# A mixture-of-experts block: one gate per pair, plain writes of both choices, and a first mixer pass that sums them

**Profile.** The page is one execution under the profiler, slowest core; times in us unless marked ns, Lnnn a source line. Parts: engine busy times, 40 slices in busy tenths (PEclk is TensorE's granted clock), DMA queues, the critical chain, the costliest instruction groups (busy, mean ns, idle before and its releaser), DMA issues.

```text
span 1026.4 us, 20394 instructions
## 1 busy us (share of the span) xinstructions
PE 914.3 (89%) x5386; PEld 780.3 (76%) x5390; DVE 591.1 (58%) x1447; ACT 340.2 (33%) x699; POOL 607.3 (59%) x549
## 2 busy tenths in 40 slices
PE   7658899999999899976997994699999999999995
PEld 7647787878878788864774773478888888888884
DVE  3765565556656565546766875855555555555552
ACT  5743342333423333311327531023322332233221
POOL 3415666767667677734305760167777777777673
PEclk9969999999999999998999995699999999999999
DMA  9576547365363654323212548133344333433332
GB/s 315 195 264 187 150 89 195 77 168 160 79 188 73 179 131 95 49 32 103 63 41 86 186 156 347 45 71 77 53 74 77 56 72 53 79 76 52 52 50 30
DMA packets 78275, 116.06 MB, mean 113 GB/s; under 512 B 12048, under 2 KB 61072, under 8 KB 77904
## 3 DMA queue, kind: packets, MB, share of 16 engines
q0 software_dynamic: 31808, 37.83, 23.1%
q1 hardware_dynamic: 32896, 51.92, 14.8%
q10 hardware_dynamic: 13520, 25.70, 7.3%
HBM read 70.99 MB, written 48.63 MB: 117 GB/s over the span
## 4 chain that ended last, share of the span: by engine, by line
PE 60%; DVE 11%; issue 8%; POOL 6%; ACT 5%; DMA 4%; ACTq 3%; SPq 2%; POOLq 0%; another core or an unknown queue 0%; DVEq 0%
PE bank L1412 32%; PE bank L1435 16%; PE bank L1421 5%; PE bank L1404 3%; POOL seq L466 2%; PE bank L1533 2%; DVE work L834 2%; DMA xg<-xn_rows,idx_i 1%; SPq L306 1%; DVE sg L1078 1%; ACTq L648 1%; DVE bnst L822 1%; ACTq L646 1%; DVE w_lo L1143 1%; ACT sg L657 1%
## 5 line engine op out<-in xcount | busy, mean ns | idle before, releaser
L1078 DVE TENSOR_TENSOR sg<-sg,bank 128x512 f32<-128x512 f32 x142 | 97.7, 688 | 309.0 <-ACT sg L657 256.9
L1412 PE MATMUL bank<-w_hi,xt_hi 128*128 x568 | 241.3, 425 | 25.3 <-DVE xt_lo L1067 19.0
L1412 PE MATMUL bank<-w_hi,xt_lo 128*128 x568 | 224.6, 395 | 0.0
L1412 PE MATMUL bank<-w_lo,xt_hi 128*128 x568 | 222.8, 392 | 0.0
L649 ACT ACTIVATE yb<-bank,gates_in 128x256 f32<-128x256 f32 x142 | 67.4, 475 | 454.1 <-issue 234.0
L477 POOL DMA_INDIRECT xg<-xn_rows,idx_i x142 | 142.6, 1004 | 98.4 <-DVE idx_i L921 55.8
L481 POOL DMA_INDIRECT gates_in<-gate_rows,idx_g x142 | 138.6, 976 | 55.3 <-issue 42.3
L1435 PE MATMUL bank<-w_hi,ft_hi 128*128 x568 | 160.0, 282 | 7.7 <-ACT yb L649 7.7
L490 POOL DMA_INDIRECT x_rows<-yb,idx_i x71 | 116.5, 1641 | 82.5 <-ACT yb L649 30.5
L1435 PE MATMUL bank<-w_hi,ft_lo 128*128 x568 | 160.5, 283 | 0.0
L1435 PE MATMUL bank<-w_lo,ft_hi 128*128 x568 | 159.0, 280 | 0.0
(11 more groups left out here) (250 smaller groups left out, 1251.5 us busy)
## 6 DMA issues: line engine op xcount, KB each, us to landing
xn_rows<-work SPq DMA_DIRECT2D x16, 512.0 KB, 3.0
w_lo_rows<-w_lo ACTq DMA_DIRECT2D x16, 512.0 KB
w_lo<-w_lo_rows SPq DMA_DIRECT2D x16, 512.0 KB
work<-x_rows SPq DMA_DIRECT2D x16, 512.0 KB, 3.8
w_lo<-w_lo_rows SPq DMA_DIRECT2D x2, 4096.0 KB, 17.5
x_all<-x SPq DMA_DIRECT2D x8, 512.0 KB, 9.3
w_lo_rows<-in_sb ACTq DMA_DIRECT2D x16, 256.0 KB
out_rows<-seq SPq DMA_DIRECT2D x8, 512.0 KB, 3.3
```

The lines of the kernel that those rows point to most:

```text
L1078: nc.vector.tensor_tensor(sg[p], sg[p], ps_g[p][:], ALU.mult).then_inc(f_step, 1)
L1412: last = nc.tensor.matmul(dst[p][:], xt[p][:, c, :], of(w), start=(c == 0 and n == 0), stop=(c == DC - 1 and n == len(parts) - 1))
```

**Old kernel.**

| stretch of the span, us | what runs there | PE busy | DVE busy | ACT busy | POOL busy | granted clock |
|---|---|---|---|---|---|---|
| 24 to 54 | first router, statistics, normalising | 19.52 | 20.59 | 22.59 | 10.86 | 0.92 |
| 54 to 66 | first router's sorting | 8.96 | 8.76 | 8.43 | 0.51 | 0.64 |
| 66 to 92 | first tiles, gates | 18.02 | 15.10 | 3.24 | 10.89 | 0.87 |
| 92 to 452 | first expert stage | 338.51 | 205.46 | 123.55 | 245.65 | 1.00 |
| 452 to 471 | its end, start of the first pass | 9.12 | 8.62 | 0.95 | 6.25 | 0.82 |
| 471 to 544 | first mixer pass | 67.18 | 48.34 | 19.84 | 18.12 | 0.98 |
| 544 to 625 | second mixer pass | 70.23 | 58.44 | 42.44 | 53.32 | 0.92 |
| 625 to 672 | second router | 25.20 | 35.17 | 3.77 | 8.57 | 0.66 |
| 672 to 1010 | second expert stage | 336.23 | 181.54 | 101.09 | 239.45 | 1.00 |

**Task.**

```python
def ffn(x):                                  # 8 experts, two per row
    gate_scores = softmax(x @ Wg)
    s, idx = top_k(gate_scores, 2)
    s = s / (s.sum(-1) + 1e-8)
    out = (silu(x @ W11[e]) * (x @ W12[e])) @ W2[e]      # for each expert e
    return sum over k of s[k] * out[idx[k]]

def mixer(T):                                # T: 4096 x 256, one sequence
    Tn = T / sqrt(mean(T * T) + 1e-6) * norm_scale
    x, z = split(Tn @ in_w.T + in_b)
    xc = pointwise(depthwise_conv3(x))
    y = (scan_forward(xc) + scan_backward(xc)) * sigmoid(z)
    return T + y @ out_w.T + out_b

x = x + 0.5 * ffn(layernorm(x))
x = x + mixer(layernorm(x))
x = x + 0.5 * ffn(layernorm(x))
```

**Patch.** The gate table holds one number for each pair of row and choice instead of eight for each row, and a gathered gate is used without an expert number. In the first expert stage a result goes with a plain scatter to `y_rows`, which has one half for the first choices and one for the second; x is no longer copied to `x1_rows`. In the first mixer pass x and both halves of y are loaded for each chunk, VectorE adds them, the sum is stored to `x1_rows`, and ScalarE normalises. In the second pass the layernorm and the residual are one scaling on ScalarE, and GpSimd adds the bias alone. In the first router VectorE normalises chunks 0 to 3 and ScalarE chunks 4 to 7, with three buffers instead of two. Two row gathers move ahead of gate gathers.

```diff
-        x1_dram = nc.dram_tensor("x1_rows", [ROWS, D], F32, kind="Internal").ap()
-        gates_dram = nc.dram_tensor("gate_rows", [P * NT, E], F32, kind="Internal").ap()
+        x1_dram = nc.dram_tensor("x1_rows", [L, D], F32, kind="Internal").ap()
+        y_dram = nc.dram_tensor("y_rows", [TOPK * L + ET * P, D], F32, kind="Internal").ap()
+        gates_dram = nc.dram_tensor("gate_rows", [P * NQ, 1], F32, kind="Internal").ap()
...
# SyncE
-            sp.dma_start(x1_dram[0:L, :].rearrange("(p t) d -> p (t d)", p=P), x.rearrange("(p t) d -> p (t d)", p=P)).then_inc(x1_out, 16)
...
-            sp.wait_ge(added, 16 * ET)
+            def load_x1(i, b):
+                sp.dma_start(xin[b], rows(x, i)).then_inc(x_in[b], 16)
+            def load_y(i):
+                for k in range(TOPK):
+                    sp.dma_start(y_in_sb[k].rearrange("p (j d) -> p j d", d=D),
+                                 y_dram[k * L + i * CH:k * L + (i + 1) * CH, :].rearrange("(j p) d -> p j d", p=P)).then_inc(y_in, 16)
+            for p in range(2):
+                sp.wait_ge(y_out[p], 16 * ((ET + 1 - p) // 2))
+            sp.wait_ge(lo_out, 32 * E)
+            load_x1(0, 0)
+            load_y(0)
+            load_x1(1, 1)
+            for i in range(NCH):
+                b = i % 2
+                sp.wait_ge(summed, i + 1)
+                if i + 1 < NCH:
+                    load_y(i + 1)
+                sp.dma_start(rows(x1_dram, i), xin[b]).then_inc(x1_out[b], 16)
+                if i + 2 < NCH:
+                    sp.wait_ge(norm_ready, i + 1)
+                    sp.wait_ge(x1_out[b], 16 * (i // 2 + 1))
+                    load_x1(i + 2, b)
...
# GpSimd
             def residual(i, m, b):
...
-                nc.gpsimd.tensor_tensor(x2[b], xin[b], t_rows[b], ALU.add).then_inc(res_step, 1)
-                pool.wait_ge(res_step, i + 1)
-                nc.gpsimd.tensor_tensor(x2[b], x2[b], outb_sb[:].unsqueeze(1).to_broadcast([P, G, D]), ALU.add).then_inc(res_ready, 1)
+                nc.gpsimd.tensor_tensor(x2[b], t_rows[b], outb_sb[:].unsqueeze(1).to_broadcast([P, G, D]), ALU.add).then_inc(res_ready, 1)
...
                 def scatter(t):
                     pool.wait_ge(ye_ready, t + (base + 1))
...
+                    if r == 0:
+                        nc.gpsimd.indirect_dma_start(y_dram, bass.IndirectOffsetOnAxis(ap=idx_s[:, t:t + 1], axis=0), yb[t % 2], None).then_inc(y_out[t % 2], 16)
+                        return
...
-                for t in range(XG):
+                for t in range(XG + 1):
                     gather(t)
                 pool.wait_ge(gates_out, 16 * (r + 1))
                 for t in range(XG):
                     gather_gates(t)
+                    if t == 1:
+                        gather(XG + 1)
...
# ScalarE
                 def output(t, h, q):
...
-                    both = act.value_load(eid[0:1, bass.ds(t + 2, 1)], min_val=0, max_val=E * E - 1)
-                    j = (both >> (E - 1).bit_length()).with_bounds(min_val=0, max_val=E - 1)
-                    e = act.value_load(order[0:1, bass.ds(j, 1)].bitcast(I32), min_val=0, max_val=E - 1)
-                    nc.scalar.activation(yb[q % 2], ps_u[:, 0:D], ACT.Copy, scale=gates_in[:, bass.ds(e + q * E, 1)]).then_inc(ye_ready, 1)
+                    nc.scalar.activation(yb[q % 2], ps_u[:, 0:D], ACT.Copy, scale=gates_in[:, q:q + 1]).then_inc(ye_ready, 1)
...
+            def norm_x1(i, b):
+                act.wait_ge(rstd_ready, i + (NCH + 1))
+                if not (isinstance(i, int) and i < 2):
+                    act.wait_ge(tr_done, i - 1)
+                for t in range(G):
+                    last = nc.scalar.activation(xn[b][:, t, :], xin[b][:, t, :], ACT.Identity, scale=rstd[:, b, 1, t:t + 1], bias=rstd[:, b, 0, t:t + 1])
+                last.then_inc(norm_ready, 1)
...
             def norm_t(i, m, b, c):
...
                 for t in range(G):
-                    last = nc.scalar.activation(t_rows[b][:, t, :], xin[b][:, t, :], ACT.Identity, bias=x1_mean[:, bass.ds(c * G + t, 1)])
-                last.then_inc(t_step, 1)
-                act.wait_ge(t_step, i + 1)
-                for t in range(G):
-                    last = nc.scalar.activation(t_rows[b][:, t, :], t_rows[b][:, t, :], ACT.Copy, scale=x1_rstd[:, bass.ds(c * G + t, 1)])
+                    at_ = bass.ds(c * G + t, 1)
+                    last = nc.scalar.activation(t_rows[b][:, t, :], xin[b][:, t, :], ACT.Identity, scale=x1_rstd[:, at_], bias=x1_mean[:, at_])
                 last.then_inc(t_ready, 1)
...
             for k in range(NCH):
                 variance_x(k)
-                if k > 0:
-                    apply_x(k - 1, (k - 1) % 2)
-            apply_x(NCH - 1, (NCH - 1) % 2)
+                if k > NCH // 2:
+                    apply_x(k - 1)
...
# VectorE
+            def apply_x(k):
+                dve.wait_ge(rstd_ready, k + 1)
...
+                for t in range(k * G, (k + 1) * G):
+                    last = nc.vector.tensor_scalar(xn_x[k % 3][:, t % G, :], x_all[:, t, :], x1_rstd[:, t:t + 1], x1_mean[:, t:t + 1], ALU.mult, ALU.add)
+                last.then_inc(norm_dve, 1)
...
+                if 3 <= k < 7:
+                    apply_x(k - 3)
...
             def stats_x1(i, m, b):
                 dve.wait_ge(x_in[b], m * 16 + 16)
+                dve.wait_ge(y_in, i * 32 + 32)
+                flat = xin[b].rearrange("p t d -> p (t d)")
+                nc.vector.tensor_tensor(flat, flat, y_in_sb[0], ALU.add).then_inc(half_sum, 1)
+                dve.wait_ge(half_sum, i + 1)
+                nc.vector.tensor_tensor(flat, flat, y_in_sb[1], ALU.add).then_inc(summed, 1)
+                dve.wait_ge(summed, i + 1)
                 ln_stats(i + NCH, b, rows_of(b))
-
-            def norm_x1(i, b):
-                if not (isinstance(i, int) and i < 2):
-                    dve.wait_ge(tr_done, i - 1)
-                ln_apply(i + NCH, b, rows_of(b), 1)
...
```

More of the change, by code:

```diff
@@ L85, in build @@
         in_slot = sb("in_slot", [P, E, E], BF16)
[L86 to L90, removed]
+        ones_of = sb("ones_of", [P, 8])
+        p_plus_1, pad_id, fence, table, edge, a_mask = ones_of[:, 0:1], ones_of[:, 1:2], ones_of[:, 2:3], ones_of[:, 3:4], ones_of[:, 4:6], ones_of[:, 6:7].bitcast(U32)
+        fours = sb("fours", [P, 2, G])
+        stat = sb("stat", [P, ET + 1])
+        x1_mean, x1_rstd = stat[:, 0:NT], stat[:, NT:2 * NT]
+        idx_s = stat[:, 0:ET].bitcast(I32)
+        ln_eps, neg_half = fours[:, 0, :], fours[:, 1, :]
+        gates_in = sb("gates_in", [P, XG])
+        pair_gates = sb("pair_gates", [P, TOPK, NT])
         ssm = sb("ssm", [P, 12])
-        a_mask = sb("a_mask", [P, 1], U32)
         ABAR, BBAR, UB, EXPA, DT, AA, ADT, DEN, RDEN, FRAC, ONE, UALL = range(12)
@@ L202, in build @@
         pad, token = part(6576, ET), part(6647, ET)
+        row_1, in_p, in_t = (part(at, ET).bitcast(I32) for at in (1540, 1850, 1921))
+        pad_rows = part(7097, ET)
         past_end, past_ends = part16(6718, ET + 1, E - 1)[:, 0:ET], part(6718 + 252, ET)
@@ L256, in build @@
         hi11_ready, hi12_ready, lo11_ready, lo12_ready, lo_out, lo_in, xt_step = (sem(n) for n in ("hi11_ready", "hi12_ready", "lo11_ready", "lo12_ready", "lo_out", "lo_in", "xt_step"))
-        x1_out = sem("x1_out")
+        x1_out = [sem(f"x1_out{b}") for b in range(2)]
+        xn_x_out = [sem(f"xn_x_out{b}") for b in range(3)]
+        y_out = [sem(f"y_out{b}") for b in range(2)]
+        y_in, half_sum, summed, norm_dve, norm_act, r_ready = (sem(n) for n in ("y_in", "half_sum", "summed", "norm_dve", "norm_act", "r_ready"))
         x_in = [sem(f"x_in{b}") for b in range(2)]
@@ L312, in _ @@
             sp.wait_ge(const_ready, 1)
-            for dram in (xn_dram, x1_dram, out):
+            for dram in (xn_dram, out):
                 sp.dma_start(dram[L:ROWS, :], zeros).then_inc(pads_out, 16)
@@ L320, in _ @@
                     load_down(sp, e)
-                sp.wait_ge(norm_ready, k + 1)
-                sp.dma_start(rows(xn_dram, k), xn[k % 2]).then_inc(xn_out[k % 2], 16)
-            sp.dma_start(x1_dram[0:L, :].rearrange("(p t) d -> p (t d)", p=P), x.rearrange("(p t) d -> p (t d)", p=P)).then_inc(x1_out, 16)
+                if k < NCH // 2:
+                    sp.wait_ge(norm_dve, k + 1)
+                else:
+                    sp.wait_ge(norm_act, k + 1 - NCH // 2)
+                sp.dma_start(rows(xn_dram, k), xn_x[k % 3]).then_inc(xn_x_out[k % 3], 16)
             def store_gates(r):
                 sp.wait_ge(gates_ready, r + 1)
-                sp.dma_start(gates_dram.rearrange("(p t) e -> p (t e)", p=P), logits[:].rearrange("p t e -> p (t e)")).then_inc(gates_out, 16)
+                sp.dma_start(gates_dram.rearrange("(p q) e -> p (q e)", p=P), pair_gates[:].rearrange("p k t -> p (k t)")).then_inc(gates_out, 16)
             def load_w2_lo(r):
@@ L351, in _ @@
```

(114 more changed lines are left out.)

100 lines of the change are left out of this document (52 added, 48 removed).

**Effect.** The kernel needs nearly the same time, 0.36% less.

The changed kernel took 1028.46 us (median of 16 runs), the kernel before 1033.07 (16 runs): ratio 0.9964, 95% interval 0.9946 to 0.9982. The profiled execution has a span of 1025.7 us against 1026.4. So the kernel is 0.4% faster, 16 us behind the forecast of 1012 and above the range that ended at 1026.

A forecast was written before the change was run, and what follows sets the result against it. TensorE was taken to set the pace in the first expert stage, with stalls, and to limit the first mixer pass's steady part. Terms -11 -2 -3 -3 -3 +10 -4 -4 = -20 us gave 1012 us, between 1000 and 1026.

The forecast's parts named there:

- First pass: First mixer pass: three loads, two additions and one y buffer cost about 10 us; TensorE remains the steady limit, ScalarE has room.
- The start of the pass: First mixer pass: TensorE needs chunk 1 before its first projection, chunk 2 before its first convolution; about 10 us later.
- The strongest way to be slower: First pass: sum-load-sum cycle exceeds TensorE by 3 us a chunk, clock lowers, router delayed; about 1040 us; slower 0.05.
- Reads of the expert number: First expert stage: ScalarE's reads before each output stand behind TensorE's stalls; removing them gives back 11 us.
- End of the first expert stage: Two accumulating scatters of 3.85 us each follow one another; plain writes don't wait for each other, 3 us less.
- Ahead of the first output: No x copy and later gate fetches save 3 us before the first tiles; ScalarE normalising half the router's rows, 3 us.
- Second pass: Second mixer pass: 4 us at the start, and 0.6 of VectorE's 1.13 us wait seven times, 4 us.
- The 4 us at the start of the pass: Second mixer pass: one ScalarE scaling (1.71) and one GpSimd sum (2.36) leave the start, saving 4 us.
- Second expert stage and end: Second expert stage with its tail: removing ScalarE's reads gives back 2 us, where TensorE loses about 4.

**Why the prediction was wrong.**

The main cause of the outcome: what the change gained in and ahead of the first expert stage it lost in the first mixer pass. The expert stage with what stands ahead of it became 30.7 us shorter, and the first pass grew from 81.4 to 114.7 us, by 33.3. Left without the two additions and the loads of y, the changed kernel's first pass took 90.1 us and the kernel 1003.4 us instead of 1028.5; with ScalarE's normalising moved one place later in its order, additions kept, the pass took 106.4 us and the kernel 1016.8. So the additions with their loads cost 24.6 us and the place of the normalising 8.3, together nearly all of the 33.3. No kernel was run without both; but the pass without additions and y was still 8.7 us longer than before the change, close to those 8.3.

- **First pass, forecast 10 us, measured 33.3: the step that failed.** The prediction put the cost into the start alone and said that in the steady pass TensorE remains the limit and that ScalarE has room. TensorE was busy 24.77 of 25.60 us there, which looks like a limit, but the pass was at the same time closed by a turn just as long: statistics on VectorE, the root on GpSimd for which VectorE waited 1.9 us, then VectorE's normalising, split and scan, 8.52 us a chunk. Work added to such a turn costs its whole length: the two additions are 2.4 us of VectorE, and with them and their loads left out the period was 10.02 us instead of 12.37. Normalising on ScalarE took 2.07 us instead of 1.38 on VectorE, and behind it, in ScalarE's order, stood the copy of rows that TensorE had long transposed, on which VectorE waited. The period became 12.37 us. ScalarE was busy 12.56 of 37.1 us, so it did have room; what counted was the order of its work. With the normalising back on VectorE the period was 11.31 us: the additions stand in the turn on either engine. The kernel was no faster (1029.1 us), because the start of the pass grew by 4.3 us, from 49.4 to 53.7.
- **The start of the pass** was sized at 10 us and took 20.7 (28.7 us from the first load to the fifth statistics before, 49.4 after). Three loads land later than one (5.85 against 3.85 us), five pairs of additions stand ahead of the fifth chunk's statistics (5 x 2.46 = 12.3 us), and TensorE, left idle for 7.4 and 6.2 us, then ran its first products at a lower granted clock (0.72 in this stretch, 0.82 before). Without additions and y the start took 31.9 us. Loading y once, additions kept, left it at 48.1: the single y buffer, which the prediction named, isn't what held it. No run leaves out the additions alone, so how the 20.7 us divide isn't shown.
- **The strongest way to be slower** that the prediction named was a cycle of summing, loading and summing 3 us longer than TensorE's work in each chunk, with a low clock at the start. The excess came (12.37 against about 8.5 us) and the clock fell, but the loads of y had no part in the cycle (with y loaded once it stayed at 12.37 us); it closed through ScalarE. The first router, which this way to be slower had delayed, ended earlier: the first row gather came 3.4 us sooner.
- **Reads of the expert number: right cause, size too small.** The prediction gave back 11 us in the first expert stage out of 18.5 us of TensorE's waits. From the first output to the first load of the next pass the stage shrank by 21.3 us (370.2 to 348.9), 2.0 of them at its end. With the two reads put back ahead of each output, and the plain scatters kept, the first load of the next pass came 31 us later and the kernel took 1060.4 us; this form of the reads has one register operation more than the kernel before, so it is no exact measure of the gain. TensorE's waits for split rows and issue fell by 14.8 us (18.5 to 3.7); in which rows the rest lies isn't settled, nor what the plain scatter gave, as no run takes the reads out and keeps the accumulating scatter.
- **End of the first expert stage, forecast 3 us, measured 2.0.** From the start of the last output to the first load of the next pass it is 5.2 us before (456.56 to 461.78) and 3.2 after (427.96 to 431.13): one plain scatter of 2.40 us stands there in place of the end of one accumulating scatter and a second of 3.56.
- **Ahead of the first output** 3 us in the router and 3 us around the gates were forecast; the first gather came 3.4 us earlier and the first output 9.4.
- **Second pass, forecast 8 us, measured 2.5** (its last transposes start at 619.8 us, 619.7 before, and the pass began 2.6 us later); the second router then lost 1.1 us. Its steady period fell by 0.6 us, from 8.55 to 7.95, as forecast. VectorE's listed wait stayed at 1.13 us, because the scan just ahead of it became 0.6 us shorter (1.89 to 1.28); what shrank is the time from the statistics to the normalising, as GpSimd, with one sum instead of two, begins the root 0.1 us behind the statistics instead of 0.8. The 4 us at the start of the pass didn't come: once the residual was shorter, VectorE waited for TensorE's projection (2.35 us ahead of its first sum). Its 16 products take 3.72 us in either kernel, but the four ahead of them took 3.68 us instead of 1.98, at a granted clock of 0.58 (549 to 552.5 us) against 1.00 before.
- **Second expert stage and end, forecast 2 us.** The sum came out, 1.9 us, but by luck. From its first gather to the last scatter the stage shrank by 5.3 us. Between the last scatter and the end of the span the changed kernel then takes 8.7 us, the kernel before 5.3; the six variants of the changed kernel show 8.7 or 8.8 as well. What fills that time isn't in the trace, and no run tries it.

**What to carry to other kernels.**

An engine busy 97% of a steady stretch needn't be its only limit: follow one iteration of the chain of waits round to where it began, and if that turn is as long as the busy engine's work, every addition to it costs its whole length. When work moves to an engine with room, look at what stands behind it in that engine's order and who waits for that; one place later can be worth more than the move. Before work moves from one stage into another that is bound by a turn, measure what its going saves in the first: here the additions that the plain scatter asks for cost 24.6 us with their loads, and with the plain scatters kept and the reads of the expert number put back, the first mixer pass began as late as before the change (462.2 and 461.8 us).

**What the runs showed of the hardware.**

Two small operations of GpSimd took 1.10 and 1.25 us beside VectorE's additions, and 0.23 and 0.19 us without them. With y loaded once, the additions of chunk 1 run at 442.70 to 445.15 us, right behind the first statistics, and GpSimd's timeline reads

```profile
442.88 1.10 POOL L481 TENSOR_SCALAR stat<-mv 128x4 f32<-128x4 f32 x1 [13.43 <-DVE mv L881]
443.97 1.25 POOL L482 TENSOR_TENSOR vars_<-mv,fours 128x4 f32<-128x4 f32 x1
```

where the changed kernel, whose VectorE waits for y at that moment, has

```profile
442.46 0.23 POOL L483 TENSOR_SCALAR stat<-mv 128x4 f32<-128x4 f32 x1 [12.79 <-DVE mv L883]
442.67 0.19 POOL L484 TENSOR_TENSOR vars_<-mv,fours 128x4 f32<-128x4 f32 x1
```

Each of the two slow operations ends as an addition ends (443.98 and 443.89, 445.22 and 445.15 us). The Trainium skill, page "SBUF — State Buffer", section "Who interferes with whom", says that a VectorE instruction with two SBUF inputs contends with a GpSimd instruction that reads SBUF; these lines agree with it. The slowing may be part of why taking the loads of y away gained nothing, which no run tests by itself: normalising of chunk 0 began at 446.94 instead of 444.59 us.

Two reads of a number ahead of an instruction, about 0.28 us each in the trace, with the register operations on what they read, cost the kernel 32 us over 142 outputs (1060.4 against 1028.5 us). The price is not the same everywhere: the first expert stage, from its first output to the first load of the next pass, became 29.9 us longer (348.9 to 378.8), 0.42 us for each of its 71 outputs, the second, from its first gather to its last scatter, 4.2 us (358.3 to 362.5), 0.06 for each. Why the second stage hides most of the price isn't shown.
